# Activation loads and stores of a second layer, issued by SyncE in a loop of its own instead of by ScalarE

**Trace summary.** The page is one execution under the profiler, slowest core; times in us unless marked ns, Lnnn a source line. Parts: engine busy times, 40 slices in busy tenths (PEclk is TensorE's granted clock), DMA queues, the critical chain, the costliest instruction groups (busy, mean ns, idle before and its releaser), DMA issues. The chain is left out here.

```text
span 2346.6 us, 32103 instructions
## 1 busy us (share of the span) xinstructions
PE 2131.7 (91%) x11280; PEld 1728.4 (74%) x11280; DVE 1441.6 (61%) x2618; ACT 1060.9 (45%) x1686; POOL 648.5 (28%) x460
## 2 busy tenths in 40 slices
PE   4599999999999999999999999993789999999965
PEld 4478787877877787778778787782677787777754
DVE  1566676666666666666666666642467776777764
ACT  1444444444344444444444444422556666565622
POOL 0033233332332333323233333331122322232221
PEclk9799999999999999999999999996899999999987
DMA  2100000000000000000000000001001010101010
GB/s 108 56 10 10 10 19 11 10 19 11 10 10 10 20 10 10 20 10 9 11 10 19 11 10 19 1 10 61 28 24 50 28 56 28 54 27 54 19 37 18
DMA packets 16598, 55.31 MB, mean 24 GB/s; under 512 B 3232, under 2 KB 3744, under 8 KB 16160
## 3 DMA queue, kind: packets, MB, share of 16 engines
q10 hardware_dynamic: 11520, 41.95, 5.0%
q1 hardware_dynamic: 4896, 11.06, 1.4%
HBM read 36.23 MB, written 16.78 MB: 23 GB/s over the span
## 5 line engine op out<-in xcount | busy, mean ns | idle before, releaser
L458 POOL TENSOR_TENSOR a_silu<-a_silu,a_route_w_spread 128x512 f32<-128x512 f32 x128 | 171.8, 1342 | 601.5 <-ACT a_silu L388 601.5
L388 ACT ACTIVATE a_silu<-a_bank 128x512 f32<-128x512 f32 x256 | 152.7, 596 | 327.6 <-PE a_bank L849 302.1
L462 POOL TENSOR_TENSOR a_act_sum<-a_silu 128x512 f32<-128x512 f32 x128 | 176.0, 1375 | 235.7 <-DVE a_silu L710 235.7
L399 ACT CAST a_act_sum_hi<-a_act_sum 128x512 fp32r<-128x512 f32 x128 | 79.3, 619 | 281.7 <-POOL a_act_sum L462 280.0
L702 DVE TENSOR_TENSOR a_silu<-a_bank,a_silu 128x512 f32<-128x512 f32 x128 | 88.2, 689 | 126.0 <-PE a_bank L52 103.1
L716 DVE TENSOR_TENSOR a_act_sum_lo<-a_act_sum,a_act_sum_hi 128x512 fp32r<-128x512 f32 x128 | 87.8, 686 | 105.7 <-ACT a_act_sum_hi L399 105.7
L706 DVE TENSOR_TENSOR a_act_lo<-a_silu,a_act_hi 128x512 fp32r<-128x512 f32 x128 | 125.0, 977 | 42.6 <-ACT a_act_hi L392 42.6
L50 PE MATMUL a_bank<-a_h_hi,a_Wg_hi 128*128 128x512 f32 x256 | 113.0, 441 | 11.1 <-issue 11.1
L710 DVE TENSOR_TENSOR a_silu<-a_bank,a_silu 128x512 f32<-128x512 f32 x128 | 87.5, 684 | 43.3 <-PE a_bank L849 41.9
L847 PE MATMUL a_bank<-a_u_hi,a_B_hi 128*128 128x512 f32 x256 | 108.3, 423 | 0.4 <-ACT a_silu L388 0.4
L50 PE MATMUL a_bank<-a_h_hi,a_Wu_hi 128*128 128x512 f32 x256 | 103.0, 402 | 0.2 <-DVE a_silu L710 0.2
(11 more groups left out here) (328 smaller groups left out, 5999.8 us busy)
## 6 DMA issues: line engine op xcount, KB each, us to landing
a_x<-in_x ACTq DMA_DIRECT2D x16, 512.0 KB, 3.9
mid<-a_x ACTq DMA_DIRECT2D x16, 512.0 KB, 2.7
b_x<-mid ACTq DMA_DIRECT2D x16, 512.0 KB, 3.3
b_x_back<-mid ACTq DMA_DIRECT2D x16, 512.0 KB, 3.3
out<-b_x_back ACTq DMA_DIRECT2D x16, 512.0 KB, 2.7
m_w<-in_wmod SPq DMA_DIRECT2D x2, 1536.0 KB, 7.7
a_x<-in_Wc SPq DMA_DIRECT2D x1, 512.0 KB, 3.9
a_x<-in_Wg SPq DMA_DIRECT2D x1, 512.0 KB, 3.2
```

The source lines that it names most:

```text
L388: act.activation(sg[:, j, :], gate_ps[:, :], ACT.Silu).then_inc(s["silu"], 1)
L458: pool.tensor_tensor(sg[:, 1, :], sg[:, 1, :], rwbs[:, p, 1, :], ALU.mult).then_inc(s["sw"], 1)
L462: pool.tensor_tensor(cb[:, :], sg[:, 0, :], sg[:, 1, :], ALU.add).then_inc(s["comb"], 1)
```

**Timings so far.**

| what | before |
|---|---|
| time, median of 3 (lowest to highest) | 2350.55 us (2348.44 to 2352.83) |
| profiled execution: time, span | 2348.38 us, 2346.6 us |
| busy over the span: TensorE, VectorE, ScalarE, GpSimd | 91%, 61%, 45%, 28% |
| mean granted TensorE clock | 0.961 |
| stretch from 2064 to 2096 us (about a steady turn): TensorE, VectorE, ScalarE busy | 30.61, 23.49, 20.45 of 32 us |
| second layer: loads of `x`, loads of `x_back`, stores, issued on ScalarE's queue | 16, 16, 16 of 512 KB |
| median from issue to landing | 3.3, 3.3, 2.7 us |

**Computes.**

```python
mod = (silu(L1_c) @ L1_wmod).reshape(16, 6, 1, -1)
sa, ca, ga, sb, cb, gb = (mod[:, n] for n in range(6))   # ga, gb kept away from 0
h = layernorm(x) * (1 + ca) + sa
x = x + ga * flow_attention(h, qkv_w, qkv_b, proj_w, proj_b)     # 16 heads, sigmoid q and k
h = layernorm(x) * (1 + cb) + sb
x = x + gb * channel_mix(h, W_r, W_k, W_v, mu_r, mu_k)           # token shift, squared relu
```

**Modification.** SyncE gets the same loop of turns as the other engines, with the two loads and the store of each turn in it, under the waits that they had on ScalarE. The load of `x_back` now stands directly behind that of `x`. The sixth weight chunk, which reuses a buffer, moves into this loop, behind the load of `x` for sequence 1. The final wait for the stores moves to SyncE too. ScalarE's other instructions keep their order.

```diff
--- before.py
+++ after.py
@@ -1054,10 +1054,30 @@
             for dst, src in ((qkb, w["qk_bias"]), (pb, w["proj_bias"]), (mur, w["mu_r"]), (muk, w["mu_k"])):
                 sp_.dma_start(dst[:, :], src).then_inc(s["vec"], 16)
             sp_.dma_start(vb[:, :], bc(w["v_bias"], [P, D])).then_inc(s["vec"], 16)
-            for n, (name, a, b) in enumerate(chunks):
+
+            def chunk(n):
+                name, a, b = chunks[n]
                 if n >= len(stage):
                     sp_.wait_ge(s["w_lo"], n - len(stage) + 1)
                 sp_.dma_start(stage[n % len(stage)][:, 0:b - a], w[name][:, a:b]).then_inc(s_stage[n % len(stage)], 16)
+
+            def turn(i, r, live):
+                ja, i2, i4 = i + 1, i - 2, i - 4
+                r2, r4 = (r + 1) % 3, (r + 2) % 3
+                if -1 in live:
+                    wait_reuse(sp_, ln0.s_mul, ja)
+                    sp_.dma_start(x[:, :, :], mid[bass.ds(ja, 1)].rearrange("a p k t -> p (a k) t")).then_inc(s["x_in"], 16)
+                if 2 in live:
+                    wait_reuse(sp_, s["stored"], i4 * 16)
+                    sp_.dma_start(xbs[:, r2, :, :], mid[bass.ds(i2, 1)].rearrange("a p k t -> p (a k) t")).then_inc(s["x_back"], 16)
+                if 4 in live:
+                    sp_.wait_ge(s["y"], i4 + 1)
+                    sp_.dma_start(x_out[bass.ds(i4, 1)].rearrange("a p k t -> p (a k) t"), xbs[:, r4, :, :]).then_inc(s["stored"], 16)
+
+            for n in range(len(stage)):
+                chunk(n)
+            turns(sp_, turn, lambda n: chunk(n) if n >= len(stage) else None)
+            sp_.wait_ge(s["stored"], 16 * NS)
 
         @block.gpsimd
         def _(pool):
@@ -1120,10 +1140,6 @@
             act.wait_ge(s["gp"], 1)
             act.wait_ge(s["vec"], 16 * 5)
 
-            def load_x(i):
-                wait_reuse(act, ln0.s_mul, i)
-                act.dma_start(x[:, :, :], mid[bass.ds(i, 1)].rearrange("a p k t -> p (a k) t")).then_inc(s["x_in"], 16)
-
             def squares(i):
                 act.wait_ge(s["x_in"], i * 16 + 16)
                 wait_reuse(act, s["hh"], i * KT)
@@ -1172,8 +1188,6 @@
                 if 1 in live:
 
                     tokens_down(i1, r1, range(KT, 2 * KT))
-                if -1 in live:
-                    load_x(ja)
                 if 1 in live:
 
                     act.wait_ge(s["s1"], i1 + 1)
@@ -1190,16 +1204,8 @@
                         modulated(curs[:, r, :], hh[:, k, :], hx0, CA, SA, k).then_inc(s["hh"], 1)
                 if -1 in live:
                     squares(ja)
-                if 2 in live:
-
-                    wait_reuse(act, s["stored"], i4 * 16)
-                    act.dma_start(xbs[:, r2, :, :], mid[bass.ds(i2, 1)].rearrange("a p k t -> p (a k) t")).then_inc(s["x_back"], 16)
                 if 0 in live:
                     qk_sigmoid(i, r, range(KT))
-                if 4 in live:
-
-                    act.wait_ge(s["y"], i4 + 1)
-                    act.dma_start(x_out[bass.ds(i4, 1)].rearrange("a p k t -> p (a k) t"), xbs[:, r4, :, :]).then_inc(s["stored"], 16)
                 if 0 in live:
                     qk_sigmoid(i, r, range(KT, 2 * KT))
                 if 1 in live:
@@ -1254,7 +1260,6 @@
                     act.activation(kh[:, :, :], dx[:, :, :], ACT.Square).then_inc(s["k2h"], 1)
 
             turns(act, turn, split_hi)
-            act.wait_ge(s["stored"], 16 * NS)
 
         @block.vector
         def _(dve):
```

**Predicted.** TensorE was taken to set the pace, busy 30.6 of 32 us. Each turn summed to about zero and the layer's start gave at best 1 us: no measurable change, 2349.8 us, range 2345 to 2354 us.

**After the run.** The kernel needs nearly the same time, 0.48% more.

The changed kernel took 2361.39 us in the median (2356.68 to 2364.30), the kernel before 2350.47 us in the same comparisons (2341.90 to 2355.62): a ratio of 1.0048, 95% interval 1.0033 to 1.0064. It is slower by about 11 us.

What follows compares the result with a forecast made beforehand.

Steps and rivals of the forecast that it cites:

- the 16.5 us of issue time taken off ScalarE: Second layer, ScalarE: removing 48 issues of 0.33 to 0.37 us, some 16.5 us in all, vanishes into waits that stay.
- 0.1 us earlier: Load of x in a turn: SyncE could issue it some 0.1 us earlier; nothing else is gained.
- the sentence on the second load: Load of x_back in a turn: issued about 4 us earlier, but its GpSimd reader waited only 0.68 us and is not urgent.
- The way to slower that was named: In 16 turns the second load delays the first by 3.3 us, losing some 1 us each: 2366 us.
- up to 1 us to gain from issuing x(0) 2.1 us earlier: Layer's start: x(0) issued at about 1609.8 instead of 1611.9 gains at best 1 us, likelier a few tenths.

**Why the prediction was wrong.**

The main cause: the load of x_back now stands directly behind the load of x, so its data land about 4 us earlier in the turn. GpSimd's addition to x_back then no longer waits for them. It starts just ahead of a small product on VectorE (128x4 elements), and the product has to wait until the addition is over: 1.85 us in place of 0.16, in all eleven steady turns (before, in none of them). This is the collision of which the points below speak. With a single wait that put the addition behind the product, and every issue left on SyncE, the kernel took 2347.65 us, 0.9993 times the kernel before (0.9975 to 1.0011), instead of 2361.39 us. With only the load of x_back moved up, and every issue left on ScalarE, the loss was there again: 2365.41 us, 1.0067 times the kernel before.

Point by point:

- The prediction held that the 16.5 us of issue time taken off ScalarE would vanish into waits that stay. That was right: ScalarE's copy and first sigmoid stand at the same place in a full-clock turn before and after, and with only the load of x moved to SyncE the kernel took 2352.23 us, 0.9998 times the kernel before (0.9985 to 1.0012). SyncE did not issue that load 0.1 us earlier, as was expected: it stands 1.47 us into the turn, before 1.44.
- The step that failed is the sentence on the second load: its reader on GpSimd "waited only 0.68 us for it and is itself not urgent", hence earlier data change nothing. The addition is indeed not urgent. But the 0.68 us of waiting was the gap in which VectorE's product ran. The prediction priced what the reader would gain and did not ask what VectorE was doing at the time to which the reader would move.
- How 1.69 us on VectorE became 0.7 us of a turn, by the positions within a full-clock turn: VectorE's multiply that empties TensorE's banks starts at 11.52 us in place of 9.83, TensorE's transposes at 12.79 in place of 12.12, ScalarE's third sigmoid at 15.31 in place of 14.59, and the turn takes 39.15 us in place of 38.44. About 1 us was slack.
- That direct part is about half of the 8.98 us lost in eleven turns. By the mean length of each kind of turn, 5 turns at full clock would be 0.71 us longer each (3.5 us) and 6 with a stretch at the lower clock 0.22 us longer each (1.3 us); the rest is that 3 of the 5 went over from full to partly lowered clock, 40.50 us in place of 39.14 (4.1 us). The clock's part goes with the collision: a low stretch 25 to 29 us into the turn, behind the transposes that now wait, stands in 6 of 11 turns of the changed kernel and in 7 of 11 with both loads issued early from ScalarE, against 1 in the kernel before, 2 with only the load of x on SyncE and none with the collision waited away. These counts are of one execution each; the mean granted clock of all executions agrees, 0.957 and 0.955 with the collision in the steady turns, 0.959, 0.959 and 0.960 without. Which gap of TensorE lets the clock fall was not isolated.
- The way to slower that was named, the second load delaying the first by 3.3 us, did not happen. With both loads issued early from ScalarE the kernel took 2365.41 us, 1.0067 times the kernel before (1.0050 to 1.0085), yet the square of x started 5.97 us into the turn, as before (5.98). The reader of x without slack was not that square but GpSimd's sum, which the prediction left out; it started no later either (4.74 us into the turn, 4.92 before). The time foreseen for that way, 2366 us, was near the measured one for another reason.
- At the layer's start the prediction saw up to 1 us to gain from issuing x(0) 2.1 us earlier. Its reader starts 0.54 us later instead, counted from the layer's first load (12.18 against 11.64): issued directly behind five weight chunks, x(0) took 7.3 us to land in place of 4.8. In the two other profiles with x(0) on SyncE the reader starts at 11.74 and 11.76, so nothing was gained there either. This is small. In all four kernels with a changed load the profiled fill, from the layer's first multiply to the first steady turn, was 2.5 to 3.4 us longer than in the profile before, also in two whose time did not change; what that difference is stays open, and the profile before is a single execution.

The Trainium skill, page SBUF — State Buffer, section "Who interferes with whom", states that a VectorE instruction with two SBUF inputs contends with a GpSimd instruction that reads SBUF; the summary at the end of that page adds that the second one to issue fully blocks until the first finishes. The trace agrees: the product reads two SBUF tiles, starts 0.06 us behind the addition and ends 0.02 us after it. By the section named first, a VectorE instruction with at most one SBUF input, outside the modes that use both port pairs, does not contend; the trace agrees here too, since the reciprocal that reads PSUM took 0.95 us with 0.38 us of the addition beside it before the change, and 0.94 us almost without it after. One pair of rows does not fit: beside GpSimd's small power (2081.26, 1.03 us, 128x4 elements), which reads SBUF too, VectorE's sum of two SBUF tiles of 128x512 (2081.64) took 0.69 us, its usual time. So not every such GpSimd instruction blocked VectorE for its whole length; why this one did not stays open.

**What to carry to other kernels.**

When a change makes data land earlier, follow the reader to its new start and list what runs on the other engines there; a reader's wait may be what keeps it out of another instruction's way. GpSimd and VectorE need this look above all. Where a long GpSimd instruction on SBUF can start just ahead of a short VectorE one that feeds TensorE, try a wait that puts it behind, so that the order does not depend on when a transfer lands; here that wait gave back the loss. In two profiles, compare the durations of the same instruction as well as the waits, for this loss stood in no list of waits on VectorE.

**What the runs showed of the hardware.**

A VectorE instruction of 128x4 elements took 0.16 us alone and 1.85 us when it started 0.06 us behind a 1.89 us GpSimd addition; the profile books the wait as VectorE's busy time (326.42 against 310.27 us in eleven turns). The kernel before already had four such cases among its 32 products of this shape, all outside the steady turns (at 1722.58, 2199.19, 2238.20 and 2276.02), and the view of that line shows the longest beside the minimum and the median, in nanoseconds:

```profile
L127 DVE SCALAR_TENSOR_TENSOR b_ln_rstd<-b_ln_stat,b_ln_rstd x32: 156/164/1851, 1624.0 to 2311.2; 128x4 f32<-128x4 f32 x32
```

The maximum, eleven times the median for one shape, was a sign that could have been read beforehand. A second one stood in every turn, the other way round: GpSimd's sum of the two halves of a sequence took about three times as long on `x_back` as on `x`, at the same shape.

```profile
L89 POOL TENSOR_TENSOR b_ln_xs<-b_x x16: 1265/1270/1279, 1616.7 to 2156.6; 128x512 f32<-128x512 f32 x16
L89 POOL TENSOR_TENSOR b_ln_xs<-b_x_back x16: 2184/3948/4084, 1710.4 to 2302.1; 128x512 f32<-128x512 f32 x16
```

In a steady turn of the kernel before, the long one starts at 2070.74, 0.17 us behind the first of three VectorE instructions with two SBUF inputs that follow one another until 2073.53, and ends at 2074.69, about the usual 1.27 us after them. No run tested this one.

Not expected either: a TensorE pause of half a microsecond more in most turns goes with fewer turns at full clock, 2 of 11 in the changed kernel and 1 of 11 with both loads issued early from ScalarE, against 5 in the kernel before, 5 with the addition held back and 4 with only the load of x on SyncE.
